# Landmark scores of a Nystrom attention from 32 rows of their head group, two groups at a time, and a new order

## The edit

The masked copies hold four places (a head's place in its group of four) instead of sixteen heads, all made by VectorE, with the mask half4 on every group's 32 rows at once. A score multiplies the 32 rows of one group only; two groups on different rows are issued in turn and write different banks. The steps a0 to a3 of TensorE become a0 and a1, each of two groups; b0 and b1 write both banks each, and b1 first waits for the matmuls of b0. GpSimd's two copies are gone. The first head index of ScalarE's b step follows the new layout in the banks. PLACES is new for all engines (GpSimd and SyncE too), with PERIOD 74.65258 instead of 74.58771; it is left out here.

```diff
@@ -349,8 +349,8 @@
         q1 = sb("q1_2", [128, 128])
         k1 = sb("k1_2", [128, M + 128])
         ql = sb("q_landmark_2", [128, M])
-        qlm = sb("q_landmarks_2", [128, H, M])
-        klm = sb("k_landmarks_2", [128, H, M])
+        qlm = sb("q_landmarks_2", [128, TJ, M])
+        klm = sb("k_landmarks_2", [128, TJ, M])
         e1 = sb("e1_2", [128, H, M])
         p2 = sb("p2_2", [128, PAIRS, M])
         e3 = sb("e3_2", [128, PAIRS, 128])
@@ -551,30 +551,30 @@
             pe.wait_ge(sem("n_qk", s), at("n_qk", s, 1))
             one(bank(s, 0, 0, D), xTin[:], w("n_v")).then_inc(sem("proj", s), 1)
             yield "n.v"
-            for t in range(4):
-                b = (t + 1) % 2
-                if t == 0:
-                    pe.wait_ge(sem("n_lm", s), at("n_lm", s, 4))
+            for half in range(2):
+                if half == 0:
+                    pe.wait_ge(sem("n_lm", s), at("n_lm", s, 3))
                     pe.wait_ge(sem("n_qk", s), at("n_qk", s, 2))
-                elif t == 1:
                     pe.wait_ge(sem("n_v9", s), at("n_v9", s, 1))
                 else:
-                    pe.wait_ge(sem("n_lm_pool", s), at("n_lm_pool", s, 1))
-                    pe.wait_ge(sem("n_exp", s), at("n_exp", s, t - 1))
+                    pe.wait_ge(sem("n_exp", s), at("n_exp", s, 2))
                 for c in range(2):
-                    h = TJ * t + 2 * c
-                    mm = one(bank(s, b, 192 * c, 192), qlm[:, h:h + 2].rearrange("p a b -> p (a b)"), k1[:])
-                mm.then_inc(sem("n_s_ps", s), 1)
-                yield f"n.a{t}"
-            for half in range(2):
-                b = 1 - half
-                if half:
-                    pe.wait_ge(sem("n_lm_pool", s), at("n_lm_pool", s, 2))
-                pe.wait_ge(sem("n_exp", s), at("n_exp", s, 3 + half))
-                for g in (2 * half, 2 * half + 1):
-                    mm = one(bank(s, b, 256 * (g % 2), 256), q1[:], klm[:, TJ * g:TJ * g + TJ].rearrange("p a b -> p (a b)"))
-                mm.then_inc(sem("n_s_ps", s), 1)
-                yield f"n.b{half}"
+                    for t in (2 * half, 2 * half + 1):
+                        mm = one(bank(s, (t + 1) % 2, 192 * c, 192),
+                                 qlm[quarters[t], 2 * c:2 * c + 2].rearrange("p a b -> p (a b)"), k1[quarters[t]])
+                        if c == 1:
+                            mm.then_inc(sem("n_s_ps", s), 1)
+                yield f"n.a{half}"
+            pe.wait_ge(sem("n_lm", s), at("n_lm", s, 4))
+            pe.wait_ge(sem("n_exp", s), at("n_exp", s, 4))
+            for i in range(2):
+                if i == 1:
+                    pe.wait_ge(sem("n_s_ps", s), at("n_s_ps", s, 6))
+                for half in range(2):
+                    g = 2 * i + half
+                    one(bank(s, 1 - half, 256 * i, 256), q1[quarters[g]], klm[quarters[g]].rearrange("p a b -> p (a b)")
+                        ).then_inc(sem("n_s_ps", s), 1)
+                yield f"n.b{i}"
             for half in range(2):
                 pe.wait_ge(sem("n_exp", s), at("n_exp", s, 5 + half))
                 for p in range(4 * half, 4 * half + 4):
@@ -967,9 +967,10 @@
                     yield f"n.p{t // 2}"
             for half in range(2):
                 act.wait_ge(sem("n_nb", s), at("n_nb", s, 5 + half))
-                for h in range(8 * half, 8 * half + 8):
-                    ins = nc.scalar.activation(e1[:, h], bank(s, 1 - half, M * (h % 8), M), ACT.Exp,
-                                               bias=sm(s, "nb1", h, 1), scale=-1.0)
+                for j in range(8):
+                    h = 8 * (j // 4) + 4 * half + j % 4
+                    ins = nc.scalar.activation(e1[:, h], bank(s, 1 - half, M * j, M), ACT.Exp,
+                                               bias=sm(s, "nb1", 8 * half + j, 1), scale=-1.0)
                 ins.then_inc(sem("n_exp", s), 1)
                 yield f"n.b{half}"
             for half in range(2):
@@ -1123,11 +1124,6 @@
             nc.gpsimd.tensor_tensor(v, v, over(sm(s, "rs", 4 * g, 2), 128), ALU.mult).then_inc(sem("y_p", s), 1)
 
         def nystrom(s):
-            for t, (src, dst) in enumerate(((ql[:], qlm), (k1[:, 0:M], klm))):
-                pool.wait_ge(sem("n_lm", s), at("n_lm", s, 2 * t + 1))
-                nc.gpsimd.tensor_tensor(dst[:, H // 2:H], every(src, H // 2), over(w("mask16", H // 2, H // 2), M), ALU.mult
-                                        ).then_inc(sem("n_lm_pool", s), 1)
-                yield f"n.lm{t}"
             rstd(s, 1)
             yield "n.out"
 
@@ -1206,8 +1202,7 @@
                 dve.wait_ge(sem("n_qk", s), at("n_qk", s, t + 1))
                 V.tensor_tensor(dst, src[:, 0:128:2], src[:, 1:128:2], ALU.add).then_inc(sem("n_lm", s), 1)
                 dve.wait_ge(sem("n_lm", s), at("n_lm", s, 2 * t + 1))
-                V.tensor_tensor(alone[:, 0:H // 2], every(dst, H // 2), over(w("mask16", 0, H // 2), M), ALU.mult
-                                ).then_inc(sem("n_lm", s), 1)
+                V.tensor_tensor(alone[:], every(dst, TJ), over(w("half4"), M), ALU.mult).then_inc(sem("n_lm", s), 1)
                 yield f"n.lm{t}"
             values_in(s, 3, 0).then_inc(sem("n_v9", s), 1)
             yield "n.v"
@@ -1233,7 +1228,7 @@
                     normalise(0)
                     yield "n.p0"
             for half in range(2):
-                dve.wait_ge(sem("n_s_ps", s), at("n_s_ps", s, 5 + half))
+                dve.wait_ge(sem("n_s_ps", s), at("n_s_ps", s, 7 + half))
                 V.tensor_reduce(sm(s, "nb1", 8 * half, 8), bank(s, 1 - half).rearrange("p (h m) -> p h m", m=M), AX, ALU.min
                                 ).then_inc(sem("n_nb", s), 1)
                 yield f"n.b{half}"
@@ -1540,10 +1535,9 @@
     part["kpos"] = np.where(at[:, None] == HD + 1, pos[None], 1).astype(f)
     part["causal"] = np.triu(np.full((128, 128), 1e30, f), 1)
     part["first"] = np.tile(EXPERTS - np.arange(EXPERTS, dtype=f), (128, 1))
-    part["mask16"] = (np.arange(128)[:, None] // TW * TJ + np.arange(128)[:, None] % TW // HD == np.arange(H)).astype(f) * f(0.5)
     part["hmask"] = (np.arange(128)[:, None] % TW // HD == np.arange(TJ)).astype(f)
+    part["half4"] = part["hmask"] * f(0.5)
     part["mhalf"] = np.full((128, 1), -0.5, f)
-    part["gmask"] = (np.arange(128)[:, None] // TW == np.arange(TG)).astype(f)
     wpack = np.concatenate([part[n] for n, _ in WEIGHTS], axis=1)
     rows = np.concatenate([a["L0_ffn_br"], a["L1_attn_bo"], a["L1_xattn_bo"], a["L1_xattn_bv"],
                            a["L1_ffn_fc1_logits"], a["L1_ffn_fc2_logits"]])[None]
```

More of the change, by code:

```diff
@@ L48 @@
     ("ident", 128), ("ones2", 128), ("ident2", M), ("qaug", 128), ("kpat", 128), ("kpos", 128),
-    ("causal", 128), ("first", EXPERTS), ("mhalf", 1), ("gmask", TG), ("hmask", TJ), ("mask16", H),
+    ("causal", 128), ("first", EXPERTS), ("mhalf", 1), ("hmask", TJ), ("half4", TJ),
 ]
@@ L64 @@
 BATCHES = B
-PERIOD = 74.58771
+PERIOD = 74.65258
 PLACES = {
     "sp": (
-        "n.xT 2.765  n.x 72.671  ",
+        "n.xT 2.509  n.x 72.415  ",
         "r1.ctxT 83.425  r1.ctx 83.485  rf.ln 233.799  ",
@@ L72 @@
     "pe": (
[16 rows of a table removed]
[16 rows of a table added]
     ),
     "act": (
[11 rows of a table removed]
[11 rows of a table added]
     ),
     "pool": (
[L104 to L107, removed]
+        "n.out 126.063  ",
+        "r1.ctx 138.271  r1.out 155.742  rm.out 191.049  r2.xbo 199.499  r2.out 209.516  ry.stats 209.750  "
+        "ry.xbo 217.003  ry.p0 225.807  ry.p1 226.576  ry.p2 230.807  ry.p3 232.216  ry.out 277.593  "
+        "rf.out 280.241  ",
     ),
     "dve": (
[17 rows of a table removed]
[17 rows of a table added]
     ),
@@ L147 @@
     "ln_T_ps": 1, "ln_rows": 1, "ln_rstd": 1, "ln_ve": 1, "n_col_ps": 4, "n_e2": 2, "n_eT": 4, "n_eT_ps": 4,
-    "n_exp": 6, "n_first_ps": 3, "n_k2T": 1, "n_lm": 4, "n_lm_pool": 2, "n_nb": 6, "n_p2": 2, "n_qk": 2, "n_rd": 1,
-    "n_s_ps": 6, "n_v9": 1, "n_w9": 1, "newton_act": 22, "newton_dve": 27, "newton_ps": 13, "newton_u": 12, "o_ps": 1,
-    "proj": 3, "sub": 1, "xT": 1, "xT_in": 16, "x_in": 16, "z": 1, "zT": 1, "zT_ps": 1,
+    "n_exp": 6, "n_first_ps": 3, "n_k2T": 1, "n_lm": 4, "n_nb": 6, "n_p2": 2, "n_qk": 2, "n_rd": 1, "n_s_ps": 8,
+    "n_v9": 1, "n_w9": 1, "newton_act": 22, "newton_dve": 27, "newton_ps": 13, "newton_u": 12, "o_ps": 1, "proj": 3,
+    "sub": 1, "xT": 1, "xT_in": 16, "x_in": 16, "z": 1, "zT": 1, "zT_ps": 1,
 }
```

## The program it belongs to

```python
Q_l = Q.reshape(b, H, M, n // M, HD).mean(axis=-2)
K_l = K.reshape(b, H, M, n // M, HD).mean(axis=-2)
kernel1 = softmax(einsum('bhnd,bhmd->bhnm', Q, K_l))
kernel2 = softmax(einsum('bhmd,bhkd->bhmk', Q_l, K_l))
kernel3 = softmax(einsum('bhmd,bhnd->bhmn', Q_l, K))
SV = matmul(matmul(kernel1, iterative_inv(kernel2)), matmul(kernel3, V))
```

## Where the time went without the edit

| what | value |
|---|---|
| profiled execution | 2582.42 us, span 2580.6 us |
| TensorE busy | 2279.9 us, 88% of the span |
| VectorE busy | 1957.8 us, 76% |
| ScalarE busy | 1443.2 us, 56% |
| GpSimd busy | 360.0 us, 14% |
| landmark scores, TensorE, four steps of one batch | 0.92, 0.82, 0.89, 0.89 us |
| q times k landmarks, TensorE, one batch | 1.99 us |
| sum of row pairs for the q landmarks, VectorE | 0.23 us |
| masked copy of q landmarks, GpSimd | 1.55 us |
| masked copy of k landmarks, GpSimd | 1.04 us |

### Profiler output for the unedited kernel

The page is one execution under the profiler, slowest core; times in us unless marked ns, Lnnn a source line. Parts: engine busy times, 40 slices in busy tenths (PEclk is TensorE's granted clock), DMA queues, the critical chain, the costliest instruction groups (busy, mean ns, idle before and its releaser), DMA issues.

```text
span 2580.6 us, 95561 instructions
## 1 busy us (share of the span) xinstructions
PE 2279.9 (88%) x40576; PEld 1845.7 (72%) x40576; DVE 1957.8 (76%) x6185; ACT 1443.2 (56%) x5093; POOL 360.0 (14%) x516
## 2 busy tenths in 40 slices
PE   6589999999999999999999999999999999999875
PEld 4467777777777777777777777777777777777763
DVE  3358887887888887788888777888877788887753
ACT  0346565655665556566555655655565565656531
POOL 0001111111111111111111111111111111111111
PEclk9589999999999999999999999999999999999995
DMA  6000000000000000000000000000000000000000
GB/s 267 5 4 7 9 9 8 9 9 5 7 9 9 9 9 9 5 7 8 8 9 8 9 5 8 8 8 9 8 9 5 8 8 9 9 8 7 4 5 3
DMA packets 29529, 35.73 MB, mean 14 GB/s; under 512 B 3240, under 2 KB 27824, under 8 KB 28464
## 3 DMA queue, kind: packets, MB, share of 16 engines
q1 hardware_dynamic: 29104, 29.62, 3.3%
HBM read 27.51 MB, written 2.10 MB: 11 GB/s over the span
## 4 chain that ended last, share of the span: by engine, by line
PE 44%; DVE 29%; ACT 18%; issue 6%; POOL 1%; DVEq 0%; ACTq 0%; POOLq 0%
PE ps L525 23%; PE ps L528 7%; ACT probs L1079 5%; PE ps L785 3%; ACT ss L993 3%; PE ps L869 3%; PE ps L802 3%; DVE probsT L1322 2%; ACT probs L1027 2%; PE ps L917 2%; ACT ey L1004 2%; DVE small L1227 2%; DVE x_rows L1186 2%; DVE small L1315 2%; DVE qk_v L1310 1%
## 5 line engine op out<-in xcount | busy, mean ns | idle before, releaser
L1027 ACT ACTIVATE probs<-ps,small 128x128 f32<-128x128 f32 x1024 | 282.5, 391 | 70.1 <-DVE small L1315 69.2
L1322 DVE COPY probsT<-ps 128x512 f32<-128x512 f32 x384 | 262.8, 684 | 75.8 <-PE ps L528 72.7
L1112 POOL TENSOR_TENSOR small<-small,weights 128x1 f32<-128x1 f32 x256 | 140.6, 549 | 1178.7 <-DVE small L1175 1178.7
L528 PE MATMUL ps<-weights,probs 128*128 128x128 f32 x1536 | 248.0, 284 | 47.1 <-POOL probs L1123 23.8
L1315 DVE TENSOR_REDUCE small<-ps 128x4 f32<-128x512 f32 x384 | 254.1, 683 | 13.0 <-PE ps L869 8.7
L528 PEld LDWEIGHTS ps<-weights,probs 128*128 128x128 f32 x1536 | 171.3, 142 | 110.4 <-POOL probs L1123 45.0
L1123 POOL TENSOR_TENSOR probs<-probs,small 128x256 f32<-128x256 f32 x128 | 108.9, 851 | 927.2 <-DVE small L1451 927.2
L1079 ACT ACTIVATE probs<-ps,small 128x128 f32<-128x128 f32 x512 | 181.3, 371 | 14.5 <-DVE small L1315 13.0
L525 PE MATMUL ps<-wz,ss 64*64 64x72 f32 x6144 | 156.0, 228 | 17.6 <-DVE wz L1269 12.2
L1268 DVE SCALAR_TENSOR_TENSOR wz<-ey,ss 128x256 f32<-128x256 f32 x320 | 147.1, 460 | 31.0 <-ACT ss L993 13.5
L989 ACT COPY ss<-ps 128x288 f32<-128x288 f32 x192 | 77.4, 403 | 158.8 <-PE ps L525 156.7
(11 more groups left out here) (200 smaller groups left out, 5288.3 us busy)
## 6 DMA issues: line engine op xcount, KB each, us to landing
weights<-in_wpack SPq DMA_DIRECT2D x1, 5703.5 KB
fc_B<-in_b SPq DMA_DIRECT2D x2, 2048.0 KB, 13.5
fc_A<-in_a SPq DMA_DIRECT2D x2, 2048.0 KB, 23.4
x_in_rows<-in_x SPq DMA_DIRECT2D x32, 64.0 KB, 1.8
x_in_T<-in_xT SPq DMA_DIRECT2D x32, 64.0 KB, 1.8
ctx_T<-in_ctxT SPq DMA_DIRECT2D x32, 64.0 KB, 1.9
ctx_rows<-in_ctx SPq DMA_DIRECT2D x32, 64.0 KB, 1.9
mask_i<-in_mask SPq DMA_DIRECT2D x32, 64.0 KB, 1.9
```

The costliest lines, as they stand in the source:

```text
L528: return nc.tensor.transpose(dst, src, ident)
L1027: ins = nc.scalar.activation(probs(s, g)[:, j], bank(s, SCORE_BANK[g], 128 * j, 128), ACT.Exp, bias=sm(s, "nb", 4 * g + j, 1), scale=-1.0)
L1112: nc.gpsimd.tensor_tensor(sm(s, out), sm(s, ve), w("mhalf"), ALU.pow).then_inc(sem(done, s), 1)
L1322: V.tensor_copy(probsT(s, n % 4).rearrange("p a b -> p (a b)"), bank(s, 2)).then_inc(sem("pT", s), 1)
```

## A guess before measuring

No engine alone was taken to bound the kernel, as three streams share in-order queues. 1.4 less 0.7 plus 0.1 gave 0.8 us a batch, times 32, so 25 us: 2560 us, between 2520 and 2597.

## On the chip

About level: a run takes 0.35% less time than it did.

| | median | range | runs |
|---|---|---|---|
| before | 2585.91 us | 2582.13 to 2588.90 | 8 |
| after | 2576.02 us | 2569.50 to 2584.75 | 8 |

The ratio is 0.9965, with a 95% interval of 0.9948 to 0.9982. The forecast was 2560 us. The profiled execution took 2576.46 us with a span of 2574.6. Its mean granted TensorE clock was 0.930 of full speed, where the kernel before had 0.951.

A forecast was written before the change was run, and what follows sets the result against it.

The forecast's parts named there:

- The shorter path into the first score: VectorE, from the copies of q and k to the first score: cheaper masked copies and k sum save 1.4 us.
- TensorE's time: Landmark scores fall from 3.5 to about 1.9 us, q scores from 1.99 to about 1.1: 2.5 us a batch.
- That less TensorE work can only help: Of TensorE's 2.5 us a batch, 0.1 counts as gain, since the other two streams gain only where they queued.
- The lost ping-pong: Landmark scores: the second pair of banks waits for both exponentials of the first, reductions start later; 0.7 us given back.
- The order: The new order of all streams may place work worse: the period in its table is 74.65 against 74.59.

## Afterwards

### Why the direction was right and the size was not

The forecast was 2560 us, 25 below the kernel before; measured were 2576.02 us, 10 below it. The main cause of the small gain: the change joins a better order of steps with a computation that gives most of it back, through TensorE's clock. The new order with the old computation took 2541.16 us, 42 us below the kernel before. The new computation on top of it took 2576.02 us, 35 us more (33 by the ratios, 0.9965 against 0.9839). It leaves TensorE too little to do around the landmark scores, and its granted clock falls from 2.4 to 1.2 GHz behind them in 22 of 28 batches. With three otherwise useless matmuls a batch put into the idle there, the changed kernel took 2554.03 us, and only one of 28 batches, an unusually long one, had the clock low there.

The direction came out right by luck. In both orders that were run, the new computation made the kernel slower: 2576.02 against 2541.16 us in the new one, 2700.46 against 2583.22 in the old one (the latter with places that I chose). What made the whole faster is the order, which the sum held at nothing.

Point by point:

- **The shorter path into the first score** was forecast as 1.4 us a batch. The durations were right: the masked copies went from 0.69 to 0.42 us, and the sum for the k landmarks from 1.07 to 0.22. The path was mis-sized: from the start of the landmark sum of q to the first score it is 2.21 us after (1247.68 to 1249.89), against 2.71 with the old computation in the same order (1299.16 to 1301.87). That is 0.5 us, because the first score now also waits for the copy of v, which ends 0.15 us before it, and because TensorE works for another stream until then; its idle ahead of this score went from 0.50 us to none. I had counted a sum of durations as a gain of path without looking for the next thing to arrive.
- **TensorE's time** was forecast to fall by 2.5 us a batch. In the same order the landmark scores fell from 2 x 1.57 to 2 x 0.92 us and the q scores from 1.99 to 1.47 at the full clock, 1.8 us together or 58 us in 32 batches. But TensorE's total busy time is the same with either computation in that order, 2255.4 and 2255.0 us, since matmuls at the lower clock take longer: the group of eight projection instructions behind the q scores took 1.91 us instead of about 1.1, and all of its kind 55.2 us instead of 34.9. The 25 us that TensorE lost against the kernel before came with the order alone. The reason given for the shorter scores did not hold either: with the scores issued group by group a step took 0.93 us, so alternating two row groups is not what makes them short.
- **That less TensorE work can only help** was the step that failed. The forecast counted it as a gain of 0.1 us a batch and never asked what it does to the clock. A fall costs 1.2 us by the periods before (75.1 against 73.9 us), where it comes late, 65 us behind the landmark sum of q; the new, early one costs 1.8 on top of a late one in the changed kernel (75.1 against 73.3). Where the clock does the same in both, the new computation does gain: 0.6 us a batch against the old one in the same order, in periods with a late fall alone (73.3 against 73.9 us) as in those with none (72.0, with the useless matmuls in, against 72.6).
- **The lost ping-pong**, that is, the new waits on pairs of banks, was forecast to cost 0.7 us a batch. TensorE waits 1.04 us ahead of the q scores in every batch from the fourth on; over the run its waits for these exponentials went from 8.8 to 40.5 us. With the old computation, whose longer scores fill more of the gap, the new waits and the one on v cost 16 us (2556.86 against 2541.16). Between the profiled executions of the two it was 11 us, of which 7.5 came in the first batches, and in the periods without a fall of the clock they cost 0.3 us (72.63 to 72.97), so the term was too large for the steady part. What it left out is that the idle helps the clock fall.
- **The order** was named as a risk, from the period written in its table (74.65 against 74.59). It was the whole source of the gain: 42 us. Two waits of the other streams fell much, TensorE's for the attention output copies from 26.6 to 12.3 us and for the copies of transposed attention weights from 27.0 to 10.4, but others grew, and which new place brings the gain is open. A constant in a table is no measurement.

How the 35 us divide can be read from the profiled executions, 33.5 us apart. Of these, 7.3 us come ahead of the fourth batch's landmark step, where the clock was low for 133 against 106 us, and 25.8 us in the 28 periods that follow, where it was low for 150 against 75 us. There the like periods are 0.59 us shorter (16.5 us in all), so an estimate of what the additional falls cost is some 42 us. This takes the waits and the computation together; the new computation without the new waits was not tried. Still open is also why the clock held in 6 of 28 batches with the same idle. And the old order with the new computation (2700.46 us, clock low for 10 to 14 us in most batches) depends on where I put the paired steps.

### What to carry to other kernels

When a change takes work from TensorE in a stretch where it already idles in between, look at the granted clock per stretch of the trace before, and treat a gap plus shorter matmuls as a possible fall of the clock that charges everything behind it. Then compare periods in which the clock did the same: that separates what the computation gains from what the clock takes. When a change brings a new order and a new computation, measure each alone: here one was worth -42 us and the other +33 by the ratios, and the sum of -9 looks like a small success of both. A saving on a path is only as long as the time until the next input arrives, so name that input first.

### What the hardware showed that I had not expected

- The clock fell with no long idle at all: TensorE was busy 2.89 of 4 us, with a gap of 1.04, and then ran at 1.2 GHz for 3.4 us. In the batch before, it was busy 2.89 of 4 us with the same gap, and the clock held. With the old computation and a 0.41 us gap (q scores over 128 rows, 1.99 us) it did not fall there in any of 28 batches.
- Taking away one fall of the clock can bring another: with useless matmuls at two places in a batch, the falls 65 us behind the landmark sum of q were gone, and 12 of 28 batches had one about 30 us behind that sum.
- Eight 32-row score instructions took 0.92 us alternating between two row groups and 0.93 us group by group, where eight over 128 rows took 1.57. In the trace the 32-row ones start in pairs, 0.04 us apart or less, one pair every 0.16 us, in both orders; the 128-row ones start one every 0.16 us.
- The sum of 128x64 for k takes 1.07 us while GpSimd's masked copy runs (1.55 us, from 1299.46 to 1301.01 in the new order) and 0.22 without it; it ends 0.09 us behind that copy. The Trainium skill, page "SBUF — State Buffer", section "SBUF: two separate sides", says that VectorE and GpSimd share a pair of ports as an exclusive lock, held for a whole instruction, which a VectorE instruction with two inputs in SBUF takes part in against a GpSimd one that reads SBUF. The trace agrees.
